# A state-space layer with routed experts on one core: VectorE's choice moved behind the gate, diagonals added in four quadrants, tail chains interleaved, some fills behind the third expert

### What does this kernel compute?

```python
# x: (8, 256, 128) f32
proj = x @ W_in                       # z, xr, B, C (4 heads x 64), dt
dt = softplus(proj[..., -4:] + dt_bias);  alpha = exp(-dt * exp(A_log))
theta = cumsum(dt)[..., None] * inv_freq
B, C = rope(B, theta), rope(C, theta)
# scan over 256 positions of each sequence and head:
h = alpha * h + 0.5*dt*alpha * outer(B_prev, x_prev) + 0.5*dt * outer(B_t, x_t)
y = C_t @ h
y = y * silu(z);  y = y / rms(y) * norm_weight;  x = layernorm(x + y @ W_out)
# experts: a shared one and the best 2 of 8, d=128, d_ff=512, f32, exact gelu
routing = softmax(x @ router_w + router_b);  sel_w, sel_idx = top_k(routing, 2)
sel_w /= sum(sel_w) + 1e-9
out = ffn_shared(x) + sum_e combine[:, e] * ffn_e(x)
x = layernorm(x + out)
```

### What was edited?

It does the following.

- `choose` is cut into `choose_first` (5 instructions) and `choose_second` (10), both called in a round right behind `gate`, ahead of `turn`; `split_low` moves behind `statistics`, `positions` ahead of `shift_rows`.
- The diagonal term: GpSimd prepares `spot`, the products of `nratio` with a matrix `eye` that holds a 32x32 identity in each quarter of the partitions; VectorE adds it in four instructions, one for each quadrant of 32 partitions and 32 columns, instead of eight of 128x128.
- GpSimd's, ScalarE's and TensorE's calls in a round are put in another order; `hold_clock` of a round has 6 matmuls instead of 4 and stands behind `rank` and `sum_squares`.
- The tail has `split_low(NE)` and the first unit's matmuls behind the choices, and holds the clock between ranks.
- Scaling of the second biases moves into the opening; fills 8 to 12 are issued behind the load of the third expert.

```diff
--- before.py
+++ after.py
@@ -46,7 +46,7 @@
 NS0 = 4
 NU = NR + T // TS
 EARLY = 1
-NSEL, NPOS, EM = 15, 3, 8
+NSEL, NPOS, EM = 15, 3, 4
 RW = P + 4
 NROW = NE * T + TS
 FILL = 10
@@ -115,6 +115,8 @@
         R = sb("R", [P, 2, 4, L])
         D2 = sb("D2", [P, 2, H, P])
         E = sb("E", [P, H, 3, P])
+        eye = sb("eye", [P, 32])
+        spot = sb("spot", [P, 2, H, 2, 32])
         Pm = sb("Pm", [P, H, 3, P])
         yg = sb("yg", [P, 2, L])
         sq = sb("sq", [P, 2, L])
@@ -248,7 +250,8 @@
         s_uv = sem("s_uv")
         s_rope = sem("s_rope")
         s_Dm = sem("s_Dm")
-        s_di = sem("s_di")
+        s_eye = sem("s_eye")
+        s_spot = sem("s_spot")
         s_E = sem("s_E")
         s_Em = sem("s_Em")
         s_S = sem("s_S")
@@ -357,9 +360,13 @@
             load_expert(1)
             load_cum(2)
             load_cum(3)
-            for q in range(4, NROW // (P * FILL)):
+            for q in range(4, 8):
                 sp.dma_start(xf[q], filler[:, :, :]).then_inc(s_fill, 16)
-            for e in range(2, NE + 1):
+            load_cum(4)
+            load_expert(2)
+            for q in range(8, NROW // (P * FILL)):
+                sp.dma_start(xf[q], filler[:, :, :]).then_inc(s_fill, 16)
+            for e in range(3, NE + 1):
                 if e + 2 < NSEQ:
                     load_cum(e + 2)
                 load_expert(e)
@@ -453,6 +460,11 @@
                                  invT[:, :].rearrange("p (o i) -> p o i", o=1).broadcast_to([P, 4 * H, HALF]),
                                  ALU.mult).then_inc(s_dtx[q], 1)
 
+            gp.memset(eye[:, :], 0.0).then_inc(s_eye, 1)
+            for q in range(4):
+                pool.wait_ge(s_eye, q + 1)
+                gp.affine_select(out=eye[:, :], in_=eye[:, :], compare_op=ALU.not_equal, fill=1.0,
+                                 base=32 * q, pattern=[[1, 32]], channel_multiplier=-1).then_inc(s_eye, 1)
             pool.wait_ge(s_dt, 1)
             pool.wait_ge(s_Aneg, 3)
             for q in range(1, 4):
@@ -475,6 +487,17 @@
                 gp.affine_select(out=D2[:, b % 2, :, :], in_=Db[b % 4][:, :, 1, :], compare_op=ALU.is_ge,
                                  fill=-FAR, base=0, pattern=[[0, H], [1, P]],
                                  channel_multiplier=-1).then_inc(s_Dm, 1)
+
+            def spots(b):
+                if b == 0:
+                    pool.wait_ge(s_eye, 5)
+                    pool.wait_ge(s_rat, 1)
+                if b > 1:
+                    pool.wait_ge(s_Em, EM * (b - 1))
+                gp.tensor_tensor(spot[:, b % 2, :, :, :],
+                                 nratio[:, 2 * b:2 * b + 2, :].rearrange("p j (h o) -> p h j o", o=1).broadcast_to([P, H, 2, 32]),
+                                 eye[:, :].rearrange("p (h j i) -> p h j i", h=1, j=1).broadcast_to([P, H, 2, 32]),
+                                 ALU.mult).then_inc(s_spot, 1)
 
             def rms_rows(b):
                 pool.wait_ge(s_rm, 2 * b + 1)
@@ -510,6 +533,10 @@
 
             def step(k):
                 if live(k, 2):
+                    if k > 1:
+                        pool.wait_ge(s_sel, NSEL * (k - 1))
+                    distances(k + 2)
+                    spots(k + 2)
                     if k < 0:
                         pool.wait_ge(s_Em, EM)
                     rotate(k + 2)
@@ -517,12 +544,10 @@
                     ln_rows(k - 1)
                 if live(k, 0):
                     rms_rows(k)
-                if live(k, 2):
-                    distances(k + 2)
+                if live(k, -2):
+                    route_rows(k - 2)
                 if live(k, -1):
                     low_part(k - 1)
-                if live(k, -2):
-                    route_rows(k - 2)
 
             def send_results(r):
                 pool.wait_ge(s_ida, r + 1)
@@ -533,6 +558,7 @@
                         in_=yr[:, r % 4, s, :], in_offset=None,
                         bounds_check=2 * T - 1, oob_is_err=False).then_inc(s_yk[r % 4], 16)
 
+            spots(0)
             distances(0)
             rotate(0)
             steps(step)
@@ -570,13 +596,15 @@
             for q in (1, 3):
                 act.wait_ge(s_hT, q + 1)
                 ac.copy(hidT[:, 512 * q:512 * q + 512], ps[:, 2 + q, :]).then_inc(s_hTc[q], 1)
+            act.wait_ge(s_rw, 64)
+            act.wait_ge(s_one, 2)
+            ac.mul(b2p[0:1, :, :], b2a[0:1, :, :], WS).then_inc(s_b2, 1)
             act.wait_ge(s_dtb, 1)
             ac.activation(dta[:, :, :], dtb[:, :, :], ACT.Abs).then_inc(s_abs, 1)
             act.wait_ge(s_abs, 1)
             ac.activation(dta[:, :, :], dta[:, :, :], ACT.Exp, scale=-1.0).then_inc(s_abs, 1)
             act.wait_ge(s_abs, 2)
             ac.activation(dta[:, :, :], dta[:, :, :], ACT.Ln, bias=1.0).then_inc(s_abs, 1)
-            act.wait_ge(s_rw, 64)
             for c in range(2):
                 ac.mul(wout[:, c, :], wout[:, c, :], vecs[:, 8 + c:9 + c]).then_inc(s_wo, 1)
             act.wait_ge(s_nA, 3)
@@ -584,6 +612,7 @@
             act.wait_ge(s_cT, 1)
             ac.copy(cumR[:, :], cumT).then_inc(s_cumR, 1)
             ac.activation(spare[:, :], expA[:, 0:1], ACT.Sin, scale=0.0).then_inc(s_A, 1)
+            ac.mul(b2h[32:33, :, :], b2a[32:33, :, :], WS).then_inc(s_b2, 1)
             act.wait_ge(s_Aneg, 2)
             for q in range(4):
                 w = slice(q * 512, (q + 1) * 512)
@@ -592,11 +621,6 @@
                 ac.activation(cosT[:, w], frac[:, w], ACT.Abs).then_inc(s_absr, 1)
                 act.wait_ge(s_absr, q + 1)
                 ac.activation(cosT[:, w], cosT[:, w], ACT.Sin, scale=-TURN, bias=half_pi[:, 0:1]).then_inc(s_cos, 1)
-            def bias_high():
-                act.wait_ge(s_one, 2)
-                ac.mul(b2p[0:1, :, :], b2a[0:1, :, :], WS).then_inc(s_b2, 1)
-                ac.mul(b2h[32:33, :, :], b2a[32:33, :, :], WS).then_inc(s_b2, 1)
-
             def tanh_z(b):
                 act.wait_ge(s_zx, 2 * b + 1)
                 if b > 0:
@@ -670,22 +694,19 @@
                 if live(k, 1):
                     exponentials(k + 1)
                     keep_x(k + 1)
+                if live(k, 2):
+                    tanh_z(k + 2)
                 if live(k, 0):
                     squares(k)
-                if live(k, 2):
-                    tanh_z(k + 2)
+                if k < 0:
+                    split_high(0)
+                split_high(k + 2)
                 if live(k, 0):
                     add_eps(k)
                 if live(k, -1):
                     normal_rows(k - 1)
                     copy_x1T(k - 1)
-                if live(k, -2):
-                    lay_rows(k - 2)
-                if k < 0:
-                    split_high(0)
-                split_high(k + 2)
-                if k == 2:
-                    bias_high()
+                    lay_rows(k - 1)
 
             def x_high(n, par):
                 r = n - NS0
@@ -742,7 +763,6 @@
             steps(step)
             squares(NSEQ - 1)
             add_eps(NSEQ - 1)
-            lay_rows(NSEQ - 3)
             normal_rows(NSEQ - 2)
             lay_rows(NSEQ - 2)
             copy_x1T(NSEQ - 2)
@@ -877,11 +897,9 @@
             def row2(ap):
                 return ap.rearrange("p (j o) -> p j o", o=1).broadcast_to([P, 2, NE])
 
-            def choose(b):
-
+            def choose_first(b):
                 n = NSEL * b
                 dS = dall[:, 2 * b:2 * b + 2, :]
-                r2 = r2all[:, 2 * b:2 * b + 2]
                 dve.wait_ge(s_lg, b + 1)
                 v.tensor_tensor(lg[:, :, :], Rb[:, 0:2 * NE].rearrange("p (j e) -> p j e", j=2),
                                 rb.rearrange("p (o e) -> p o e", o=1).broadcast_to([P, 2, NE]), ALU.add).then_inc(s_sel, 1)
@@ -895,6 +913,11 @@
                                        op0=ALU.is_equal, op1=ALU.mult).then_inc(s_sel, 1)
                 dve.wait_ge(s_sel, n + 4)
                 v.tensor_reduce(rr[:, 1, :], q1[:, :, :], AX_X, ALU.min).then_inc(s_sel, 1)
+
+            def choose_second(b):
+                n = NSEL * b
+                dS = dall[:, 2 * b:2 * b + 2, :]
+                r2 = r2all[:, 2 * b:2 * b + 2]
                 dve.wait_ge(s_sel, n + 5)
                 v.tensor_tensor(o12[:, 0, :, :], im8[:, :, :], row2(rr[:, 1, :]), ALU.is_equal).then_inc(s_sel, 1)
                 dve.wait_ge(s_sel, n + 6)
@@ -943,12 +966,12 @@
                                        op0=ALU.mult, op1=ALU.subtract).then_inc(s_wl, 1)
 
             def diagonal(b):
-                for h in range(H):
-                    for j in range(2):
-                        dve.wait_ge(s_E, 8 * b + 2 * h + j + 1)
-                        e = E[:, h, 2 * j, :]
-                        v.scalar_tensor_tensor(out=e, in0=ident[:, :], scalar=nratio[:, 2 * b + j, h:h + 1], in1=e,
-                                               op0=ALU.mult, op1=ALU.add).then_inc(s_Em, 1)
+                dve.wait_ge(s_E, 8 * b + 8)
```

(66 more changed lines are left out.)

### Where does the old version spend its time?

How to read it: one execution, slowest core, us unless ns; L and a number is a source line. 1 busy time by engine, 2 the same in 40 slices (tenths; PEclk the granted TensorE clock), 3 DMA queues, 4 the chain that set the end, 5 groups by cost and what they waited for, 6 DMA issues and landing times.

```text
span 299.2 us, 6952 instructions
## 1 busy us (share of the span) xinstructions
PE 249.3 (83%) x2193; PEld 202.9 (68%) x2193; DVE 213.9 (71%) x585; ACT 169.4 (57%) x437; POOL 148.6 (50%) x200
## 2 busy tenths in 40 slices
PE   7999677488869597887798582999999999999980
PEld 4686456377657565765566372988888888899980
DVE  1256699473997979897957779777778677778570
ACT  2459481526393435536425942467888888886062
POOL 8134316043567647676373672016566665675080
PEclk9799799956959759795969776899999999999997
DMA  7745999540403030210010111112222222200822
GB/s 227 303 138 180 271 415 400 191 140 16 126 11 97 1 106 2 72 36 29 10 38 0 45 55 47 38 39 76 71 83 58 80 61 83 70 30 4 274 79 69
DMA packets 22165, 30.46 MB, mean 102 GB/s; under 512 B 3088, under 2 KB 17111, under 8 KB 22132
## 3 DMA queue, kind: packets, MB, share of 16 engines
q1 hardware_dynamic: 18928, 25.04, 26.0%
q0 software_dynamic: 2496, 4.27, 4.3%
q10 hardware_dynamic: 708, 0.72, 0.8%
HBM read 15.88 MB, written 15.04 MB: 103 GB/s over the span
## 4 chain that ended last, share of the span: by engine, by line
PE 48%; DVE 19%; issue 7%; POOL 5%; DMA 2%; ACT 1%; SPq 0%; POOLq 0%; ACTq 0%; DVEq 0%
DVE E L950 6%; PE ps L1398 6%; PE ps L1397 5%; PE ps L1230 4%; PE ps L1399 4%; PE ps L1341 4%; PE ps L1342 4%; PE ps L1343 4%; POOL routed_rows L507 3%; PE ps L1263 3%; PE ps L1358 2%; PE ps L1392 2%; PE ps L1291 2%; PE ps L1245 1%; PE ps L1453 1%
## 5 line engine op out<-in xcount | busy, mean ns | idle before, releaser
L531 POOL DMA_INDIRECT routed_results<-cum,idall x46 | 47.9, 1040 | 45.7 <-ACT cum L720 36.8
L1398 PE MATMUL ps<-w2p,U 128*128 (+1 forms) x248 | 49.2, 224 | 0.0
L1397 PE MATMUL ps<-w2p,V 128*128 (+1 forms) x248 | 48.8, 224 | 0.0
L1399 PE MATMUL ps<-w2p,U 128*128 (+1 forms) x248 | 48.7, 222 | 0.0
L1003 DVE TENSOR_TENSOR V<-dt,U 128x512 f16<-128x512 f32 x62 | 42.9, 693 | 2.1
L1001 DVE CAST U<-dt 128x512 f16<-128x512 f32 x62 | 28.4, 458 | 18.7 <-PE ps L1399 18.1
L507 POOL DMA_INDIRECT routed_rows<-rows,posu x32 | 32.8, 1025 | 14.4 <-issue 7.3
L712 ACT ACTIVATE dt<-ps,bcur 128x256 f32<-128x256 f32 x92 | 36.3, 486 | 0.0
L465 POOL TENSOR_TENSOR R<-U,V 128x512 f32<-128x512 f32 x8 | 10.2, 1274 | 35.6 <-DVE V L836 30.4
L1398 PEld LDWEIGHTS ps<-w2p,U 128*128 128x128 f16 x248 | 24.6, 99 | 2.8 <-issue 0.2
L1341 PE MATMUL ps<-xh,sc 128*128 128x256 f16 x92 | 25.4, 276 | 0.2 <-ACT dt L712 0.2
(11 more groups left out here) (228 smaller groups left out, 667.0 us busy)
## 6 DMA issues: line engine op xcount, KB each, us to landing
routed_rows<-filler SPq DMA_DIRECT2D x13, 660.0 KB, 11.5
cum<-routed_rows SPq DMA_DIRECT2D x23, 132.0 KB, 2.1
w1r<-in_w SPq DMA_DIRECT2D x9, 256.0 KB, 2.9
w2r<-in_w SPq DMA_DIRECT2D x9, 256.0 KB, 4.3
cum<-cum_rows SPq DMA_DIRECT2D x4, 512.0 KB, 9.5
dt<-cum_rows SPq DMA_DIRECT2D x4, 512.0 KB, 6.0
hid<-in_hidden SPq DMA_DIRECT2D x4, 256.0 KB, 5.5
cosT<-routed_results SPq DMA_DIRECT2D x4, 256.0 KB, 3.9
```

What stands on the lines that cost most here:

```text
L531: gp.indirect_dma_start(out=yk, out_offset=bass.IndirectOffsetOnAxis(ap=idall[:, r, s:s + 1], axis=0), in_=yr[:, r % 4, s, :], in_offset=None,
L1397: te.matmul(to, gl[:, par, c0:c0 + P], w2e[:, f, 0, :], start=False, stop=False)
L1398: te.matmul(to, gh[:, par, c0:c0 + P], w2e[:, f, 1, :], start=False, stop=False)
L1399: m = te.matmul(to, gh[:, par, c0:c0 + P], w2e[:, f, 0, :], start=False, stop=(f == FC - 1))
```

### How fast was the old version?

| | |
|---|---|
| median of 3 runs | 298.0 us (297.18 to 298.78) |
| profiled execution's own time | 301.33 us |
| its span | 299.2 us |
| mean granted TensorE clock | 0.879 |
| PE / DVE / ACT / POOL busy | 249.3 / 213.9 / 169.4 / 148.6 us |
| chain that ended last | PE 48%, DVE 19%, issue 7%, POOL 5%, DMA 2%, ACT 1% |

### What was predicted before the run?

It took VectorE and TensorE waiting for each other as the bound, then TensorE's own order. Seven rounds at 2.2 us give 15 us, plus 1 us each from first diagonals and tail and some load wait: 282 us, range 274 to 291.

### What happened to the run time?

Faster: a run takes 5.8% less time than it did.

The kernel took 281.02 us (median of 4 runs, 280.36 to 283.3) against 298.39 us (297.18 to 301.23) before: a ratio of 0.942, 95% interval 0.933 to 0.951. The profiled execution took 281.33 us, its span is 279.5 us, and the mean granted TensorE clock rose from 0.879 to 0.954. Some executions of any of these kernels are slower by some per cent at a lower clock; the ratios leave them out, the medians keep them.

A forecast was written before the change was run, and what follows sets the result against it.

The forecast's parts named there:

- The choice into VectorE's idle time: Sequence loop, VectorE: the 3.4 us choice moves behind the gate into idle time, weight division returns 1.3 us; path loses 4.1 us.
- The diagonals: Sequence loop, VectorE: eight diagonal additions of 3.35 us become four of 256 elements on 32 partitions, 1.4 us, 2 us less.
- TensorE's order as the new limit: Sequence loop: TensorE cannot follow all of VectorE's 4.1 us, its own order becomes the limit; 2.2 us gained a round.
- projecting z ahead of the scores: TensorE's order in a loop round: projecting z before the scores loses about 0.7 us.
- The clock: TensorE in the loop: gains 1 to 2.5 us a round if the missing gap lets the clock stay high.
- The third expert: Sequence loop: the third expert, loaded earlier, gives back some of its load's wait; no size in us given.
- The opening: Ahead of the steady rounds: the first diagonals give 1 us more gain.
- contrary case: Clock stays low while GpSimd's new products and ScalarE's bias scaling lengthen the opening: 300 us; chance of slower 0.04.
- The tail: After the loop: the shared weights' split moves out from before the scatters, 1 us less; twelve GpSimd scatters in a row stay.
- The sum: Whole sequence loop: 2.2 us a round over seven rounds, 15 us; 282 us predicted for the kernel.

### Why was the prediction right in its time, and where its steps missed?

**The main cause.** The rounds of the sequence loop became shorter, for two reasons: VectorE's path from the turn to the next product of the scores fell from 11.3 to 8.6 us, with the router's choice out of it and 1.6 us less of diagonal additions, and one round lost its wait for an expert's weights. The three steady rounds went from 17.1 to 14.6 us on average, and the round that waited for the weights from 20.2 to 12.5 us. 281.0 us lie 1 us from the forecast 282 and well inside 274 to 291. No single part does it. Moving VectorE's choice behind the gate and the weight split behind the statistics, with nothing else, took the kernel only to 293.8 us (0.980 of the time before); moving the third expert's load ahead of the late fills, with nothing else, to 293.6 us (0.979); all of the routing's order and the loads together to 290.8 us (0.969), with steady rounds still at 15.6 to 17.0 us. The whole change has 0.942. Putting the choice back in the finished kernel gave 312.4 us with rounds of 20.6 to 20.9 us, since TensorE's new order needs it early.

**The choice into VectorE's idle time: right in direction, incomplete.** The forecast said that the choice would fill the time in which VectorE idled for the projection, and it does: the turn now follows it at once. It took the end of TensorE's wait ahead of the routing matmuls as part of this. With choice and split alone exchanged, TensorE still waited 2.04 and 2.06 us in two rounds, for the positions, which stood behind diagonal additions of 3.35 us; in a third round, where these took 2.18 us, it waited 0.46 us. With the positions ahead of the additions and the rank earlier on TensorE, 0.46 us are left in every round. The forecast also gave the weight split back at its old 1.3 us. At its new place it takes 1.49 and 0.68 us where it took 0.68 us twice: GpSimd's product of the rotation runs beside its first half. In the steady rounds of every kernel with the new place this half took 1.4 to 1.5 us, once 1.1, and in the last round, without that neighbour, 0.66 us. So VectorE's path from the turn to the next product of the scores fell by 2.6 us (from 11.26 to 8.63 us) in the round traced, and not by 4.1.

**The diagonals: the size nearly right, the reason mostly wrong.** The forecast gave the quadrants 1.4 us instead of 3.35 and 2 us of gain a round. They took 1.76 us, 1.6 us less than before. But eight old additions in the finished kernel took 2.18 us: the quadrants are worth 0.4 us a round, and the other 1.2 us came from GpSimd. In the trace before, the eight took 3.35 us in the four rounds in which GpSimd's selections for the distances ran beside them, and 2.18 us in the two in which they did not. With the selections alone put back into the finished kernel, the quadrant additions grew from 1.76 to 2.41 us in two rounds; together these rounds took 30.19 instead of 29.49 us, and why one of them grew by 0.9 us and the other not at all is open. The Trainium skill (SBUF — State Buffer, "SBUF: two separate sides") says that a VectorE operation with two SBUF inputs and a GpSimd operation that reads SBUF exclude each other for a whole instruction. The traces agree: eight additions took 1.2 us more beside two selections of 1.4 us in all.

**TensorE's order as the new limit: wrong.** The forecast had TensorE as the limit of the new round. In the rounds of 14.85 and 14.64 us TensorE is busy 11.99 us and VectorE 14.01 and 13.81 us, and TensorE waits 0.20 us for VectorE's product, while VectorE's rows in the second of them show no wait. With the eight old additions put back, VectorE's work was 0.4 us longer and so were these rounds. The limit moved from a loop through both engines to VectorE. The price of projecting z ahead of the scores was right: TensorE waits 0.68 us for a copy.

**The clock: right that it rises, too high in price.** The granted clock of the three steady rounds rose from about 0.8, a mix of 1.2 and 2.4 GHz, to 0.88 in the first and 1.00 in the two others, which is 2.4 GHz throughout. In these two the projection took 1.97 us, where the rounds before had 2.65 to 3.75 us. The forecast gave it 1 to 2.5 us a round. Without the clock-holding matmuls of the rounds the clock was 0.83 to 0.85, but a round only 0.3 to 0.5 us longer. The kernel took 285.8 us (ratio 0.953, whose interval overlaps that of the whole change); 2.2 us of the difference came behind the last round, between the two last projections to the output. The Trainium skill (TensorE: Matmul & The Clock Gate, "HAM oscillation — how this bites in real kernels") tells of a loop in which waits for DMA between bursts of matmuls bring the lower clock back in every pass. No run here shows that case: TensorE's gaps before were shorter waits for VectorE, of 2.1 us, at a clock of 0.80.

**The third expert: mis-sized.** The forecast counted "some of its load's wait". In the trace before, TensorE stood 4.29 us in that round, and the new order of loads alone cut the round from 20.2 to 13.4 us. Moving only VectorE's half of the split cut it to 17.4 us, with TensorE waiting 2.88 us for a copy behind ScalarE's half. In the finished kernel the old order costs only 1.5 us of that round (13.97 against 12.52), although ScalarE again waits 5.17 us, because both halves of the split stand where the turn does not wait for them. Two parts of the change cure the same wait, and their gains don't add.

**The opening: the sign was wrong.** The forecast gave 1 us of gain to the first diagonals and left the moved bias work for its contrary case. From the first projection to the third, the kernel before took 17.05 us and the kernel after 19.19 us. The subtraction for the biases (1.35 us on VectorE) now stands ahead of the loop, and GpSimd's rotation beside it took 2.43 us instead of 1.27. The next turn on VectorE began 8.12 us after the first projection instead of 6.97; the remaining 1.0 us of the stretch is not traced to a cause. Over all traces this stretch took 15.5 to 17.1 us with the old opening and 17.6 to 20.3 us with the new one, so a single trace gives its size only roughly.

**The tail: mis-sized.** The forecast had 1 us, by moving the shared split away from the last residual. That came (3.14 instead of 4.13 us from the last projection to the output to its residual). Another 2.4 us came from ahead of it, since the two last projections to the output stand 4.26 us apart instead of 6.69; matmuls at the upper clock make 1.8 us of these (the first projection 1.14 instead of 2.06 us, four clock-holding matmuls 1.03 instead of 1.91). The twelve scatters in a row on GpSimd, at the end of which the routed units start, take 14.8 us from the first start to the last, 15.4 before: nearly unchanged, as forecast.

**The sum: right by luck in part.** The forecast took 2.2 us from each of seven rounds, 15 us. Only five rounds hold a choice. The three steady ones gained 2.0 to 2.8 us each, and the last two 2.4 us together, 9.7 us in all. The sum came out because parts that were too small (the long round with 7.7 us, the tail) stood against two rounds too many, one part with the wrong sign (the opening) and one too large (the clock).

What is open: how the rest, some 8 us by the ratios 0.969 and 0.942, between the routing's order with the loads (290.8 us) and the whole change (281.0 us) divides between GpSimd's and ScalarE's orders, the quadrants and the tail. Taken back alone, fills, quadrants and selections each cost 1.7 to 2.6 us by the medians, with intervals that overlap that of the whole change; only the rounds in the traces tell them from nothing.

### What carries over to other kernels?

When one engine's work moves off a loop's path, look in the trace for what stands next behind the same wait: here the choice, the positions behind the additions and the stretched additions stood one behind another, and moving the first alone (with the weight split) gave a third of the gain. Look also at what runs beside the new place: the moved weight split grew by 0.8 us there. A short operation that takes different times in different rounds is a sign of a neighbour: compare the rounds, find what runs beside it, and move that before rewriting the operation. Two cures for one wait don't add, so take each away from the finished kernel before pricing it.

### What did the runs show of the hardware?

- Eight f32 additions on VectorE with two inputs in SBUF, 128x128 each, took 2.18 us with no selection of GpSimd beside them and 3.35 us with two of them in the kernel before (2.94 to 3.40 us in another); the first of the selections grew from 0.64 to 0.77 us. VectorE's turn, which reads PSUM, kept its 1.23 us beside such selections.
- The first half of VectorE's weight split (two inputs in SBUF, 128x512) took 0.68 us where it stood before and 1.49 us with GpSimd's product of 128x512 running beside it; the second half, after that product, kept 0.68 us.
- Four additions on 32 partitions with 256 elements took 1.76 us, 0.44 us each, not much less than eight on 128 partitions with 128 elements, 2.18 us in all. Both pass 1024 elements in each partition that they touch; adding to a quarter of the places saved a fifth of the time.
- With six clock-holding matmuls in a round (1.45 us) three rounds had granted clocks of 0.88, 1.00 and 1.00; without them 0.85, 0.83 and 0.84.
- A load of 256 KB issued at 41.8 us, behind nine fills of 660 KB in the same queue, was waited for until 55.4 us; issued as early with four of the nine ahead of it and the other five behind, it was used at 48.9 us with no wait.
